# Clipping and lessening the shortest row group on GpSimd instead of VectorE

### Which function is being tuned?

```python
scores = jax.nn.relu(jnp.einsum('bhqd,bhkd->bhqk', q, k)) * R_hat[None]
causal = jnp.triu(jnp.ones((n, n), dtype=bool), k=1)
scores = jnp.where(causal[None, None], -jnp.inf, scores)
attn = jax.nn.softmax(scores / np.sqrt(hd).astype(x.dtype), axis=-1)
ctx = jnp.einsum('bhqk,bhkd->bhqd', attn, val)
```

### Which lines change?

The four second passes of group 0 leave VectorE. GpSimd does the same operation on the same rows in six pieces of 128 or 256 keys (`clip`), issued among its masks of groups 0 and 2; the masks of a unit get a new order, the semaphore counts that TensorE waits for follow it, and `pace` no longer counts a second pass for group 0. Everything else, and the number of masks, is as before.

```diff
--- before.py
+++ after.py
@@ -612,7 +612,7 @@
         factor_in = [unit0.factor_in, sem("factor_in1")]
         vx_done = sem("vx_done")
         s_psum, scaled = sem("s_psum"), sem("s_scaled")
-        row_done, diag_done = sem("row_done"), sem("diag_done")
+        row_done, diag_done, clipped = sem("row_done"), sem("diag_done"), sem("clipped")
         t_psum, t_read = sem("t_psum"), sem("t_read")
         pv_done, o_done = sem("pv_done"), sem("o_done")
         inv_done, normed = sem("inv_done"), sem("normed")
@@ -638,6 +638,11 @@
         first_slot = [next(s for s, x in enumerate(slots) if tiles[x[0]][0] == u) for u in range(NU)]
         last_slot = first_slot[1:] + [NS]
         last_slot = [s - 1 for s in last_slot]
+        CLIPS = 6
+        pool_clips = {n for n, (u, q, r) in enumerate(tiles) if q == 0}
+        row_done_at = {n: i + 1 for i, n in enumerate(n for n in range(len(tiles)) if n not in pool_clips)}
+        masked_at = {n: QT * u + {0: 11, 1: 16, 2: 12, 3: 4}[q] for n, (u, q, r) in enumerate(tiles) if r == QUAD - 1}
+        slot_of = {n: s for s, (n, k0, kn) in enumerate(slots)}
         first_chunk = [next(c for c, x in enumerate(chunks) if x[0] == u) for u in range(NU)]
         last_chunk = [c - 1 for c in first_chunk[1:] + [NC]]
         chunk_at = {(u, *block): c for c, (u, half, blocks) in enumerate(chunks) for block in blocks}
@@ -645,7 +650,7 @@
         ends_tile = lambda s: s + 1 == NS or slots[s + 1][0] != slots[s][0]
         pace = [0]
         for s, (n, k0, kn) in enumerate(slots):
-            second = SECOND_WORK + (k0 + kn) // 2 if ends_tile(s) else 0
+            second = SECOND_WORK + (k0 + kn) // 2 if ends_tile(s) and n not in pool_clips else 0
             pace.append(pace[-1] + SLOT_WORK + kn + second)
 
         def row_free(s):
@@ -787,18 +792,49 @@
             for i in range(2):
                 nc.gpsimd.memset(vx[i][:, :, HD:HD + 1], 1.0).then_inc(consts, 1)
             pool.wait_ge(consts, 2)
-            for n, (u, q, r) in enumerate(tiles):
-                b, h, t = u // H, u % H, QUAD * q + r
-                if n % QT == 0:
-                    if h == 0:
-                        pool.wait_ge(v_in[b % 2], 16 * (b // 2 + 1))
-                    if u >= 2:
-                        pool.wait_ge(pv_done, last_chunk[u - 2] + 1)
-                    nc.gpsimd.tensor_copy(vx[u % 2][:, :, 0:HD], v_ctx[b % 2][:, :, h * HD:(h + 1) * HD]).then_inc(vx_done, 1)
+
+            def clip(u, r, k0, kn):
+                s = slot_of[tile_at[u, 0, r]]
+                row = rows[0][:, r, k0:k0 + kn]
+                pool.wait_ge(scaled, s + 1)
+                nc.gpsimd.tensor_scalar(row, row, 0.0, top[:, s % NTOP:s % NTOP + 1], ALU.max, ALU.subtract).then_inc(clipped, 1)
+
+            def mask(u, q, r, clips=None):
+                t = QUAD * q + r
                 diag = rows[q][:, r, t * P:(t + 1) * P]
-                pool.wait_ge(row_done, n + 1)
+                if q == 0:
+                    pool.wait_ge(clipped, CLIPS * u + clips)
+                else:
+                    pool.wait_ge(row_done, row_done_at[tile_at[u, q, r]])
                 nc.gpsimd.affine_select(out=diag, in_=diag, compare_op=ALU.is_ge, fill=MASKED, base=0,
                                         pattern=[[-1, P]], channel_multiplier=1).then_inc(diag_done, 1)
+
+            for u in range(NU):
+                b, h = u // H, u % H
+                if h == 0:
+                    pool.wait_ge(v_in[b % 2], 16 * (b // 2 + 1))
+                if u >= 2:
+                    pool.wait_ge(pv_done, last_chunk[u - 2] + 1)
+                nc.gpsimd.tensor_copy(vx[u % 2][:, :, 0:HD], v_ctx[b % 2][:, :, h * HD:(h + 1) * HD]).then_inc(vx_done, 1)
+                mask(u, 3, 0)
+                for r in range(1, QUAD):
+                    mask(u, 3, r)
+                clip(u, 0, 0, P)
+                mask(u, 0, 0, 1)
+                clip(u, 1, 0, 2 * P)
+                mask(u, 0, 1, 2)
+                clip(u, 2, 0, P)
+                mask(u, 2, 0)
+                clip(u, 2, P, 2 * P)
+                mask(u, 0, 2, 4)
+                mask(u, 2, 1)
+                clip(u, 3, 0, 2 * P)
+                mask(u, 2, 2)
+                clip(u, 3, 2 * P, 2 * P)
+                mask(u, 0, 3, 6)
+                mask(u, 2, 3)
+                for r in range(QUAD):
+                    mask(u, 1, r)
 
         @block.scalar
         def _(act_e):
@@ -873,6 +909,8 @@
             def less_max(s):
                 n, k0, kn = slots[s]
                 u, q, r = tiles[n]
+                if n in pool_clips:
+                    return
                 row = rows[q][:, r, 0:k0 + kn]
                 dve.wait_ge(scaled, s + 1)
                 nc.vector.tensor_scalar(row, row, 0.0, top[:, s % NTOP:s % NTOP + 1], ALU.max, ALU.subtract).then_inc(row_done, 1)
@@ -936,10 +974,12 @@
                 u, half, blocks = chunks[c]
                 for q in sorted({q for q, r, k in blocks}):
                     n = tile_at[u, q, QUAD - 1]
-                    if blocks[0][2] == 0:
-                        pe.wait_ge(row_done, n + 1)
+                    if blocks[0][2] == 0 and n in pool_clips:
+                        pe.wait_ge(clipped, CLIPS * (u + 1))
+                    elif blocks[0][2] == 0:
+                        pe.wait_ge(row_done, row_done_at[n])
                     if blocks[-1][2] >= QUAD * q:
-                        pe.wait_ge(diag_done, n + 1)
+                        pe.wait_ge(diag_done, masked_at[n])
 
             def transposed(j):
                 for c in (2 * j, 2 * j + 1):
```

### What did one profiled run look like?

The page is one execution under the profiler, slowest core; times in us unless marked ns, Lnnn a source line. Parts: engine busy times, 40 slices in busy tenths (PEclk is TensorE's granted clock), DMA queues, the critical chain, the costliest instruction groups (busy, mean ns, idle before and its releaser), DMA issues. The chain is left out here.

```text
span 3817.9 us, 122938 instructions
## 1 busy us (share of the span) xinstructions
PE 3611.7 (95%) x51200; PEld 2270.9 (59%) x51200; DVE 2769.0 (73%) x5593; ACT 1655.8 (43%) x3138; POOL 846.5 (22%) x1486
## 2 busy tenths in 40 slices
PE   7999999999999999989999999999999999999998
PEld 4555555555555555556666666666666666666666
DVE  4444444444444443279999999999999999999996
ACT  3222222222222222136666655665565555655655
POOL 1333333333333333311111111111111111111110
PEclk9999999999999999989999999999999999999999
DMA  3111100111011000232222222223222223222221
GB/s 104 34 33 33 33 32 29 33 33 33 27 33 33 27 25 28 64 94 66 68 67 69 69 69 80 77 77 91 65 80 75 78 74 90 62 79 80 80 77 39
DMA packets 111304, 223.33 MB, mean 58 GB/s; under 512 B 8160, under 2 KB 85472, under 8 KB 102624
## 3 DMA queue, kind: packets, MB, share of 16 engines
q1 hardware_dynamic: 110816, 216.19, 19.3%
HBM read 165.70 MB, written 50.47 MB: 57 GB/s over the span
## 5 line engine op out<-in xcount | busy, mean ns | idle before, releaser
L807 ACT ACTIVATE probs<-ps_attn 128x512 f32<-128x512 f32 x2176 | 1182.1, 595 | 808.1 <-PE ps_attn L955 806.0
L973 PE MATMUL ps_attn<-probs,vx 128*32 128x128 f32 x17408 | 831.6, 277 | 15.3 <-issue 11.1
L955 PE MATMUL ps_attn<-ident,rows 64*128 64x64 f32 x17408 | 785.5, 230 | 29.0 <-issue 14.7
L878 DVE TENSOR_SCALAR rows<-rows,row_max 128x1664 f32<-128x1664 f32 (+15 forms) x1024 | 801.3, 783 | 0.0
L955 PEld LDWEIGHTS ps_attn<-ident,rows 64*128 64x128 f32 x17408 | 639.9, 139 | 257.0 <-issue 138.9
L800 POOL TENSOR_SCALAR_AFFINE_SELECT rows<-rows 128x128 f32<-128x128 f32 x1024 | 302.2, 295 | 1809.3 <-DVE rows L878 1809.3
L441 DVE TENSOR_TENSOR act<-ps,silu_w 128x512 f32<-128x512 f32 x256 | 175.2, 689 | 641.2 <-POOL silu_w L238 641.2
L973 PEld LDWEIGHTS ps_attn<-probs,vx 128*32 128x32 f32 x17408 | 460.1, 110 | 226.2 <-issue 21.6
L238 POOL TENSOR_TENSOR silu_w<-silu,weightT 128x512 f32<-128x512 f32 x256 | 339.2, 1325 | 1066.1 <-ACT silu L312 1065.3
L869 DVE CUSTOM_DVE_ANT_0 rows<-ps_attn,early 128x640 f32<-128x640 f32 (+7 forms) x512 | 452.0, 883 | 29.4 <-PE ps_attn L932 29.1
L869 DVE CUSTOM_DVE_ANT_0 rows<-ps_attn,factor 128x640 f32<-128x640 f32 (+7 forms) x512 | 452.2, 883 | 16.7 <-PE ps_attn L932 16.4
(11 more groups left out here) (105 smaller groups left out, 2952.6 us busy)
## 6 DMA issues: line engine op xcount, KB each, us to landing
early<-table SPq DMA_DIRECT2D x32, 1024.0 KB, 19.3
factor<-table SPq DMA_DIRECT2D x32, 1024.0 KB, 19.1
q_parts<-early SPq DMA_DIRECT2D x96, 128.0 KB
k_parts<-early SPq DMA_DIRECT2D x96, 128.0 KB
early<-q_parts SPq DMA_DIRECT2D x32, 384.0 KB
early<-k_parts SPq DMA_DIRECT2D x64, 192.0 KB
qx<-q_parts SPq DMA_DIRECT2D x32, 384.0 KB
kx<-k_parts SPq DMA_DIRECT2D x64, 192.0 KB
```

The lines of the kernel that those rows point to most:

```text
L807: nc.scalar.activation(dst, src, func, scale=scale).then_inc(t_read, 1)
L878: nc.vector.tensor_scalar(row, row, 0.0, top[:, s % NTOP:s % NTOP + 1], ALU.max, ALU.subtract).then_inc(row_done, 1)
L955: last[h] = nc.tensor.transpose(bank_of("half", (j, h))[:, at:at + HALF], rows[q][own, r, k * P:(k + 1) * P], ident[own, own])
L973: last = mm(ps[a * QW:(a + 1) * QW, ACC, q * P:(q + 1) * P].rearrange("p (h c) -> p h c", h=2), vx[u % 2][:, k, :], probs_of(c, a), start= ...
```

### How fast was the old version?

| | before |
|---|---|
| median of 3 runs | 3822.94 us |
| profiled execution, its own time | 3819.74 us |
| its span in the trace | 3817.9 us |
| busy, TensorE / VectorE / ScalarE / GpSimd | 3611.7 / 2769.0 / 1655.8 / 846.5 us |
| VectorE first passes (L869), plain and continued, sum of the four groups | 452.0 + 452.2 + 259.0 + 258.9 us |
| VectorE second passes (L878) | 1024, 801.3 us, mean 783 ns |
| GpSimd masks (L800) | 1024, 302.2 us, mean 295 ns |
| GpSimd product of two operands, first stage (L238, 128x512) | 256, mean 1325 ns |
| granted TensorE clock, mean | 0.991 |

### Faster or slower?

Slower: a run takes 1.3% more time than it did.

The changed kernel takes 3873.82 us (median of 4 runs, 3869.29 to 3876.70): 1.0131 times the kernel before, 95% interval 1.0114 to 1.0149, some 50 us slower. The profiled execution took 3869.29 us, its span is 3867.5 us, and the granted TensorE clock averaged 0.986.

A forecast was written before the change was run, and what follows sets the result against it. VectorE, 94% busy, was taken to bound the attention stage; removing 1526 ns per unit over 64 units gives at most 97.7 us, of which two thirds, 65 us, were counted: 3758 us, between 3730 and 3798.

The forecast's parts named there:

- What bounds: Attention stage, 64 units of about 34.7 us: VectorE bounds it, busy 2097 of 2220 us (94%), TensorE 2043 (92%).
- 97.7 us, the most it can give: Four second passes per unit leave VectorE: 1526 ns, over 64 units at most 97.7 us.
- TensorE's 1.7 us of waiting per unit can be taken up: Score matmuls wait 1.7 us per unit for PSUM slots; against 1.53 us removed, two thirds counted: 65 us.
- GpSimd's work is hidden: Six pieces of 0.3 to 0.65 us, 2 to 3.5 us per unit, fit GpSimd's over 25 us idle.
- the short rows come ready later: Shortest group's rows come ready some 7 us later; TensorE transposes them about half a unit behind VectorE, so no new wait.
- The way to slower that was named: GpSimd's passes over SBUF rows hold VectorE up: 2.5 us per unit lost against 1.5 saved, about 3887 us; slower 0.09.

### Why was the prediction wrong?

**The cause.** The changed kernel is 1.31% slower because the edit of `pace`, VectorE's estimated work per slot, reorders TensorE's program. The kernel before with that reordering alone, VectorE still doing every second pass, took 3876.1 us, 1.46% more than before; the changed kernel with the old order took 3813.4 us, 0.33% less. Of the reordering, two slots per unit make the loss: the first slot of the longest row (2048 keys) was made one batch of outputs later, and the slot of the shortest row (128 keys) was moved behind it into one batch with the other three short ones. With just these two slots put back the changed kernel took 3814.2 us, 0.39% less than before; with the shortest row's slot alone moved late, the kernel before lost 0.81%, 31 us, and with the longest row's slot alone left late the changed kernel stood 0.95% above the kernel before. VectorE does the second pass over the longest row, 1.28 us, only behind the first pass of the shortest row. When that row's scores come late, VectorE cannot do the long pass while TensorE is held up by something else, and TensorE, with both PSUM slots taken and only one output left to do, waits for it afterwards: 0.98 us in a traced unit with an output projection, where it had waited 0.16 us before. A wait of 0.8 us or more stood there in 61 of 62 units, in 33 before the change.

**"What bounds": the step that failed first.** The prediction said that VectorE bounds the stage because it was busy 94% of it. (The stretch read for that, from 1560 us on, begins some 108 us before the first exponential of the stage, so that a unit takes 33.3 and not 34.7 us; from 2300 to 3000 us VectorE was busy 683.2 of 700 us, 98%.) It does not bound alone: 56.5 us less of busy time on VectorE gave 13 us in the old order, and nothing measurable in the new one. A busy share does not tell who waits for whom. TensorE works in a fixed order with two PSUM slots, and each of the two engines waits for the other at steps of its own; work taken off VectorE elsewhere than at TensorE's waits makes VectorE wait.

**"97.7 us, the most it can give": mis-sized.** The four second passes have 1526 ns of length per unit, but they overlap the accumulator read at their start and the next first pass at their end. VectorE's busy time fell from 2769.0 to 2712.5 us, 56.5 us or 0.88 us per unit.

**"TensorE's 1.7 us of waiting per unit can be taken up": wrong by place.** The sum set 1.53 us of relief against 1.7 us of waiting and counted two thirds, 65 us. Split by steps of a unit, TensorE waited 0.27, 0.42, 0.86 and 0.18 us at four places, and the first three lie at passes that the change doesn't shorten: 0.86 us of it at the 1.28 us second pass of the longest row. Only the 0.18 us stood behind the shortest group's second passes; with the clips on GpSimd and the old order that wait fell to 0.01, and the 0.86 stayed, at 0.87. In place of the rest VectorE waited for scores itself, 0.84 us per unit in the step behind the short rows where it had waited 0.06. The 0.17 us are 11 us over 64 units, near the 13 measured.

**The order was taken as unchanged.** The line of the diff that leaves the second pass out of `pace` was read as bookkeeping and had no term in the sum. It was the whole loss: 1.46% with VectorE's second passes left where they were.

**"GpSimd's work is hidden": right, though mis-sized.** A piece took 0.71 us (128 keys) or 1.14 us (256), not 0.3 to 0.65; a unit needs 5.99 us, not 2 to 3.5 (six pieces of 0.3 to 0.65 us would have been 1.8 to 3.9). With pieces of one column, 0.29 us each, the kernel stayed at 1.0151 times before, so this costs nothing here. That the short rows come ready later made no new wait either: TensorE's weight loads waited for GpSimd's masks 3.8 us before and 5.1 us after, in 700 us.

**The way to slower that was named** (GpSimd holds VectorE up, 3887 us) comes near the time and is not what happened: VectorE's first pass of 768 keys took 952 ns beside a piece and 951 ns without one, its first pass of 1024 keys 1219 ns before and 1222 after, its second pass of 2048 keys 1281 and 1282. The Trainium skill, "Perfetto Trace Analysis", section "Optimizing Scalar/DVE Operations", says that moving work between VectorE and GpSimd might not help, since they share an SBUF port. It did not help much here, but by these lengths the port was not the reason. What a piece does to a second pass is hardly shown: the two met twice, and one second pass of 1280 keys that began under a piece took 941 ns in place of 883.

**What stays open.** By the runs of one kernel the granted TensorE clock goes with the time: ten runs of the changed kernel in the old order lie between 3805.9 us at 0.993 and 3825.7 us at 0.986, 2.8 us per thousandth. The changed kernel ran at 0.985 to 0.986 and the kernel before at 0.988 to 0.991, about 0.9895 in the mean of thirteen runs, so that by an estimate from these runs some 11 us of the 50 came by way of the clock. The traces give as much: the clock fell to its lower level, 1.2 GHz, in 18 of the 62 units after and in 9 before, and an undisturbed unit in which it fell took 34.07 us after, against 32.81 us. In the changed kernel's trace 16 of the 20 falls in the stage came within 1 us of the end of TensorE's wait of some 0.98 us at the four short slots. The wait alone does not settle it: with only the shortest row's slot late it stood in 60 units, and the clock fell in 11. Whether the added waits lowered the clock was not tried.

### What carries over to other kernels?

Where a program's order is computed from an estimate of work, a change of that estimate is a change of its own: work out both orders and compare them before summing durations. Relief of an engine is worth only what the other engine waits for at those very instructions, so split the waits by their place in the repeating unit and not by engine. A long pass hides only if it can start while the engine that waits for it has other work; one short slot made late, which must be read ahead of that pass, cost 31 us here. And look at more than one unit: a mean of 0.86 us hid units that waited 0.16 us and units that waited 1.4.

### What did the runs show of the hardware?

GpSimd's clip of float32 rows cost 713 ns for 128 columns and 1140 ns for 256: 3.3 ns per column, with 289 ns for a piece of one column. VectorE did the same 256 columns in 348 ns.

Between GpSimd and VectorE a hold-up is seen, but on GpSimd's side. GpSimd's instructions and VectorE's, after, in one stretch:

```profile
2519.15 1.20 POOL L809 TENSOR_SCALAR_AFFINE_SELECT rows<-rows 128x128 f32<-128x128 f32 x2
```

```profile
2519.03 0.88 DVE L916 TENSOR_SCALAR rows<-rows,row_max 128x1280 f32<-128x1280 f32 x1
```

Two masks, 292 ns each by their median, took 1.20 us, and the first began while a second pass of VectorE was running. In the whole trace 65 of the 1024 masks began so; these, and no others, took over 400 ns, 914 in their median and 918 at most. The second pass kept its length (882 ns in its mean, 883 before). The Trainium skill, "SBUF — State Buffer", section "Who interferes with whom", says that of GpSimd and a VectorE instruction in a two-port mode the one that issues first keeps the shared ports for all of its run, and the other waits. The masks held up behind second passes agree with that; that these passes ran in such a mode no row shows. The other way round nothing was held up: 49 second passes of 128 keys, before, began 175 to 184 ns before the end of a mask and kept their lengths. First passes, which read one input from SBUF and one from PSUM, kept theirs beside GpSimd's pieces too, 952 and 951 ns for 768 keys.
